# New work tables, a reordered prologue and constant products on TensorE in a token-embedding, attention and ternary feed-forward block

## What was changed

The tables FIRST, FULL and FULL_2 have their items in other slots (LAST is as before). The prologue's items after `fro` are in another order. The two products of query pair 1 go to the banks of `o_ps` instead of `m_ps`, and a new item `placed` empties the four query banks, two on ScalarE, two on VectorE inside `fold`. The branch value `wide` has a semaphore of its own, raised earlier in `fold`. TensorE, once the constants are made and the first four token tiles are in, multiplies `ones` by `ident` 24 times into `o_ps`. The diff, with the FULL table and the repeated wait lines cut:

```diff
@@ -54,29 +54,29 @@
...
-    3: [("xT", 0)], 4: [("xT", 1)], 5: [("xT", 2)], 6: [("xT", 3)], 7: [("proj", 0)], 8: [("proj", 1)],
...
-    34: [("xq", 6), ("v", 0), ("diag", 0)], 35: [("gq", 3), ("stat", 0)],
...
-    43: [("down", 3), ("v", 2), ("scale", 1)], 44: [("fold", 1)], 45: [("split", ("k", 0))],
...
-    59: [("gT", 7), ("split", ("q", 1))], 60: [("down", 7)], 61: [("stats", 1)], 63: [("norm", 1)],
...
+    0: [("xT", 0)], 1: [("xT", 1)], 2: [("xT", 2)], 3: [("xT", 3)], 4: [("qa", 0), ("q", 0)], 5: [("ka", 0)],
...
+    36: [("xq", 7), ("gT", 2), ("diag", 0), ("base", 0)], 38: [("split", ("k", 0))],
...
+    43: [("down", 1)], 44: [("up", 7), ("absq", 1)], 45: [("qrow", 1)],
...
+    57: [("down", 5), ("gq", 7)], 58: [("down", 6), ("stats", 1)], 59: [("va", 3)], 60: [("v", 3)],
+    61: [("gT", 7)], 62: [("norm", 1), ("down", 7)],
...
@@ -84,23 +84,22 @@
 
 
 FIRST = {
-    0: [("c.qa", 2)], 1: [("c.q", 2)], 2: [("c.qa", 3)], 3: [("c.q", 3), ("c.sq", 1)],
-    4: [("c.absq", 1), ("c.ka", 2)], 5: [("c.k", 2), ("c.fro", 1), ("c.qrow", 1)],
-    6: [("stats", 0), ("c.ka", 3)], 7: [("c.k", 3), ("c.sk", 1)], 8: [("c.diag", 1)],
-    9: [("c.stat", 1), ("norm", 0), ("xT", 0), ("xT", 1)],
-    10: [("c.scale", 1), ("c.fold", 1), ("xT", 2), ("xT", 3)], 11: [("c.split", ("k", 1))],
-    12: [("c.split", ("q", 1))], 13: [("wload", 0), ("ka", 0)], 14: [("k", 0)], 16: [("qa", 0), ("q", 0)],
-    17: [("ka", 1)], 18: [("k", 1)], 19: [("qa", 1), ("sk", 0)], 20: [("q", 1)], 21: [("qa", 2), ("sq", 0)],
-    22: [("wabs", 0), ("q", 2)], 23: [("qa", 3), ("absq", 0)], 24: [("q", 3), ("wsum", 0)],
-    25: [("ka", 2), ("sq", 1)], 26: [("k", 2), ("wsum", 1)], 27: [("qrow", 0), ("ka", 3)],
-    28: [("k", 3), ("absq", 1)], 29: [("sk", 1)], 31: [("tern", 0), ("load", 0)], 32: [("xsum", 0)],
-    33: [("fro", 0)], 36: [("wT", 0), ("fro", 1)], 37: [("wT", 1), ("base", 0), ("diag", 0), ("qrow", 1)],
-    38: [("tern", 1), ("stat", 0)], 39: [("va", 0), ("scale", 0), ("fold", 0)], 40: [("v", 0)],
-    41: [("diag", 1)], 42: [("stat", 1), ("scale", 1)],
-    43: [("wT", 2), ("fold", 1), ("split", ("k", 0)), ("gather", 0)], 44: [("va", 1)], 45: [("v", 1)],
-    46: [("va", 2)], 47: [("v", 2)], 48: [("va", 3), ("split", ("q", 0))], 49: [("v", 3)],
-    50: [("wT", 3), ("stage", 0), ("stats", 1)], 52: [("norm", 1)],
-    58: [("split", ("k", 1)), ("split", ("q", 1))],
+    0: [("c.ka", 2), ("c.k", 2)], 1: [("c.qa", 2)], 2: [("c.q", 2), ("stats", 0)], 3: [("c.ka", 3)],
+    4: [("c.k", 3)], 5: [("c.qa", 3), ("norm", 0)], 6: [("c.q", 3)], 7: [("xT", 0), ("c.sq", 1)],
+    8: [("c.absq", 1), ("xT", 1)], 9: [("c.fro", 1), ("c.sk", 1), ("c.qrow", 1)],
+    10: [("c.diag", 1), ("xT", 2)], 11: [("c.scale", 1), ("xT", 3)], 12: [("c.stat", 1)],
+    13: [("c.fold", 1), ("c.split", ("k", 1)), ("qa", 0), ("c.split", ("q", 1))], 14: [("q", 0)],
+    16: [("qa", 1)], 17: [("q", 1), ("xsum", 0)], 18: [("qa", 2)], 19: [("q", 2)],
+    20: [("wload", 0), ("qa", 3)], 21: [("q", 3), ("absq", 0)], 22: [("qrow", 0)], 23: [("ka", 0)],
+    24: [("k", 0)], 25: [("ka", 1)], 26: [("load", 0), ("sq", 0), ("k", 1), ("sq", 1)], 27: [("ka", 2)],
+    28: [("k", 2)], 29: [("fro", 0)], 30: [("sk", 0), ("fro", 1), ("split", ("k", 0))], 31: [("base", 0)],
+    33: [("diag", 0)], 34: [("va", 0), ("absq", 1)], 35: [("v", 0)], 36: [("qrow", 1)],
+    37: [("wabs", 0), ("ka", 3)], 38: [("k", 3)], 39: [("stat", 0)], 40: [("va", 1), ("fold", 0)],
+    41: [("v", 1), ("sk", 1)], 42: [("wsum", 0)], 43: [("diag", 1), ("scale", 1), ("scale", 0)],
+    44: [("split", ("q", 0))], 45: [("split", ("k", 1))], 46: [("wsum", 1)], 47: [("stat", 1)],
+    48: [("tern", 0), ("va", 2)], 49: [("v", 2), ("stage", 0)], 50: [("gather", 0), ("va", 3), ("tern", 1)],
+    51: [("v", 3)], 52: [("wT", 0)], 53: [("fold", 1), ("wT", 1)], 54: [("wT", 2)],
+    55: [("split", ("q", 1)), ("wT", 3)], 58: [("stats", 1)], 59: [("norm", 1)],
 }
 
 
@@ -121,10 +120,11 @@
 PRE_ITEMS = table(("head_stats", 0, 0), ("head_norm", 0, 0), ("xT", 0, 0), ("xT", 2, 0), ("head_stats", 1, 0),
                   ("head_norm", 1, 0), ("k", 0, 0), ("q", 0, 0), ("xT", 1, 0), ("xT", 3, 0), ("xsum", 0, 0),
                   ("k", 1, 0), ("q", 1, 0), ("v", 0, 1), ("sq", 0, 1), ("absq", 0, 1), ("fro", 0, 1),
-                  ("split", ("k", 0), 1), *[("place", ("k", p, j), 1) for j in range(2) for p in range(2)],
-                  ("sk", 0, 1), ("v", 1, 1), ("qrow", 0, 1), ("v", 2, 1), ("scale", 0, 1), ("diag", 0, 1),
-                  ("v", 3, 1), ("stat", 0, 1), ("split", ("q", 0), 1), ("gather", 0, 1), ("fold", 0, 2),
-                  *[("place", ("q", p, j), 2) for j in range(2) for p in range(2)])
+                  ("sk", 0, 1), ("qrow", 0, 1), ("scale", 0, 1), ("diag", 0, 1), ("v", 1, 1),
+                  ("split", ("k", 0), 1), ("stat", 0, 1), *[("place", ("k", p, j), 1) for j in range(2) for p in range(2)],
+                  ("split", ("q", 0), 1), ("v", 2, 1), ("v", 3, 1),
+                  *[("place", ("q", 1, j), 2) for j in range(2)], *[("place", ("q", 0, j), 2) for j in range(2)],
+                  ("fold", 0, 2), ("placed", 0, 2), ("placed", 1, 2), ("gather", 0, 2))
 
 TAIL_ITEMS = table(*[("proj", t, 0) for t in range(NT)], ("rstd", 0, 0),
                    *[(name, range(t, t + 1) if name == "gelu" else t, n + 2)
@@ -419,8 +422,12 @@
         @block.tensor
         def _(pe):
             def setup():
+                pe.wait_ge(const_step, CONSTANTS)
+
+                pe.wait_ge(head_in[0], 16 * 4)
+                for n in range(24):
+                    nc.tensor.matmul(o_ps[:, n % 2, 0:P], ones[:], ident[:], start=True, stop=True)
                 pe.wait_ge(w_in, 16 * 4)
-                pe.wait_ge(const_step, CONSTANTS)
 
             def turn(t):
 
@@ -433,6 +440,18 @@
                                                gq[:, t % 2, k * P:(k + 1) * P], ident_bf[:])
                 last.then_inc(turn_full, 1)
 
+            def place_pair(arg, bank):
+
+                which, p, j = arg
+                w = 0 if which == "k" else 1
+                pe.wait_ge(setup_step, FILLS)
+                pe.wait_ge(part_ready, w + 1)
+                for c in range(2):
+                    last = nc.tensor.matmul(bank, place[:, w, c, p * P:(p + 1) * P].bitcast(F32R),
+                                            rings[w][c][:, j * HALF:(j + 1) * HALF].bitcast(F32R),
+                                            start=(c == 0), stop=(c == 1))
+                return last
+
             def products(name, arg, first):
 
                 if name in FIRST_HALF:
@@ -444,12 +463,15 @@
                     turn(it[1])
                 if it[0] not in UNITS_OF and it[0] not in FIRST_HALF:
                     return
-                u = base + first[it]
+                u = base + first.get(it, 0)
                 bank = m_ps[:, u % 2, :]
                 late = it[0].startswith(LATE)
                 name, arg, beta, key = named(it, b)
                 if name not in R_NAMES:
                     beta = b - 1
+                if arg == ("q", 1, 0) or arg == ("q", 1, 1):
+                    place_pair(arg, o_ps[:, arg[2], :]).then_inc(o_placed, 1)
+                    return
 
                 pair_of = ("xT", 2 + arg % 2 if b < 0 else 3) if name in ("q", "k") else None
                 needs = None if late else {"q": pair_of, "k": pair_of, "v": ("xT", 3), "qa": ("xT", 3), "ka": ("xT", 3),
@@ -521,15 +543,7 @@
                     nc.tensor.matmul(bank, ones[:], diag_of(beta, arg).rearrange("p c n -> p (c n)"),
                                      start=True, stop=True).then_inc(unit_full, 1)
                 elif name == "place":
-                    which, p, j = arg
-                    w = 0 if which == "k" else 1
-                    pe.wait_ge(setup_step, FILLS)
-                    pe.wait_ge(part_ready, w + 1)
-                    for c in range(2):
-                        last = nc.tensor.matmul(bank, place[:, w, c, p * P:(p + 1) * P].bitcast(F32R),
-                                                rings[w][c][:, j * HALF:(j + 1) * HALF].bitcast(F32R),
-                                                start=(c == 0), stop=(c == 1))
-                    last.then_inc(unit_full, 1)
+                    place_pair(arg, bank).then_inc(unit_full, 1)
                 elif name == "proj":
                     pe.wait_ge(o_norm, (beta + 1) * DT)
                     for k in range(DT):
@@ -576,6 +590,8 @@
                         pe.wait_ge(v_staged, b * NG + og // HALVES + 1)
                     if b * OGS + og >= 2:
                         pe.wait_ge(o_read, b * OGS + og - 1)
+                    else:
+                        pe.wait_ge(q_placed, og + 1)
                 for hh in range(GH):
                     last = nc.tensor.matmul(o_ps[32 * hh:32 * hh + 32, og % 2, :],
                                             vs[og // HALVES % 2][:, j, hh, :],
@@ -628,8 +646,8 @@
```

(69 more changed lines are left out.)

## The computation

```python
h = take(projection, idx)
h = h + attn(layernorm(h))          # 16 heads of 16; sim = -(q_row_2 - 2 q.k + k_col_2) / denom
h = h + ffn(layernorm(h))           # bitlinear (ternary weights, 8-bit rows), gelu, bitlinear
# in attn, per head:
q_row_2 = max(sum(abs(q), -1)) ** 2
k_col_2 = max(sum(abs(k), over tokens)) ** 2
denom = sqrt(sum(q * q)) * max(sum(abs(x), over tokens))
attn = softmax(sim); weighted = attn @ v; out = weighted @ W_proj + b_proj
```

## Where the time went without the edit

| | before |
|---|---|
| median of 3 runs | 863.4 us (861.02 to 863.54) |
| the profiled execution's own time | 861.15 us |
| its span | 859.4 us |
| TensorE (PE) busy | 736.0 us, 86% |
| ScalarE (ACT) busy | 563.3 us, 66% |
| VectorE (DVE) busy | 507.4 us, 59% |
| GpSimd (POOL) busy | 159.4 us, 19% |
| granted TensorE clock, mean | 0.932 |

### One profiled run, no edit

The page is one execution under the profiler, slowest core; times in us unless marked ns, Lnnn a source line. Parts: engine busy times, 40 slices in busy tenths (PEclk is TensorE's granted clock), DMA queues, the critical chain, the costliest instruction groups (busy, mean ns, idle before and its releaser), DMA issues.

```text
span 859.4 us, 12346 instructions
## 1 busy us (share of the span) xinstructions
PE 736.0 (86%) x4348; PEld 275.9 (32%) x4348; DVE 507.4 (59%) x1250; ACT 563.3 (66%) x584; POOL 159.4 (19%) x163
## 2 busy tenths in 40 slices
PE   1769797989997999999999999999899899955564
PEld 1332222333233333343333233433232223313232
DVE  6653824575513677868636887685046753704995
ACT  0216564867984677698876786897868889850331
POOL 5040030025101214071111140300102043002110
PEclk9989898999999999999999999999999899996655
DMA  3047087163846072726672635248556171011001
GB/s 105 12 126 110 8 262 126 23 105 120 154 126 108 2 113 60 112 55 158 136 147 64 98 74 81 47 114 147 124 110 99 26 143 31 15 36 52 1 0 50
DMA packets 31217, 74.75 MB, mean 87 GB/s; under 512 B 12452, under 2 KB 14116, under 8 KB 30636
## 3 DMA queue, kind: packets, MB, share of 16 engines
q1 hardware_dynamic: 26988, 64.43, 37.7%
q0 software_dynamic: 3072, 8.39, 3.5%
q10 hardware_dynamic: 1088, 1.05, 0.4%
HBM read 47.63 MB, written 21.76 MB: 81 GB/s over the span
## 4 chain that ended last, share of the span: by engine, by line
PE 52%; DVE 15%; ACT 12%; DMA 9%; issue 5%; SPq 4%; POOL 2%; DVEq 0%; ACTq 0%; POOLq 0%
PE o_ps L580 18%; PE s_ps L639 13%; ACT probs L715 8%; PE m_ps L489 5%; PE m_ps L536 4%; DMA sums<-o_sb 3%; DMA hid<-in_L_ffn_W 3%; DVE hid L1297 3%; PE m_ps L566 2%; PE m_ps L498 2%; DMA inv_dram<-sums 2%; PE m_ps L551 2%; PE m_ps L559 2%; ACT hid L701 1%; DMA parts_dram<-work 1%
## 5 line engine op out<-in xcount | busy, mean ns | idle before, releaser
L715 ACT ACTIVATE probs<-s_ps 128x1024 f32<-128x1024 f32 x512 | 491.7, 1023 | 165.4 <-PE s_ps L639 164.3
L580 PE MATMUL o_ps<-probs,vs 128*32 128x512 f32 x2048 | 277.6, 615 | 0.6 <-ACT probs L715 0.6
L639 PE MATMUL s_ps<-qh,kh 64*128 64x512 f32 x1024 | 215.4, 475 | 14.4 <-ACT probs L715 12.5
L639 PEld LDWEIGHTS s_ps<-qh,kh 64*128 64x128 f32 x1024 | 87.1, 188 | 183.2 <-ACT probs L715 146.9
L489 PE MATMUL m_ps<-xT,wqkv 128*128 128x512 f32 x128 | 70.9, 662 | 2.5 <-ACT xT L680 1.4
L580 PEld LDWEIGHTS o_ps<-probs,vs 128*32 128x32 f32 x2048 | 40.6, 108 | 82.7 <-issue 81.1
L1297 DVE SCALAR_TENSOR_TENSOR hid<-m_ps,sx,b_row 128x512 f32<-128x512 f32 x64 | 45.2, 745 | 17.6 <-PE m_ps L551 16.7
L946 POOL TENSOR_TENSOR h<-h,b_row 128x256 f32<-128x256 f32 x32 | 23.3, 729 | 168.3 <-DVE xq L1257 165.9
L536 PE MATMUL m_ps<-wp,attn 128*128 128x256 f32 x128 | 36.8, 431 | 19.9 <-POOL attn L962 19.9
L1118 DVE TENSOR_SCALAR qk<-m_ps,bqk 128x512 f32<-128x512 f32 x30 | 22.3, 747 | 45.5 <-PE m_ps L489 45.5
L953 POOL COPY vs<-vn 128x512 f32<-128x512 f32 x16 | 9.9, 621 | 198.3 <-PE o_ps L580 133.8
(11 more groups left out here) (147 smaller groups left out, 698.9 us busy)
## 6 DMA issues: line engine op xcount, KB each, us to landing
parts_dram<-work SPq DMA_DIRECT2D x32, 512.0 KB
qh<-parts_dram SPq DMA_DIRECT2D x90, 128.0 KB
kh<-parts_dram SPq DMA_DIRECT2D x30, 256.0 KB
attn<-o_sb SPq DMA_DIRECT2D x64, 64.0 KB, 2.4
a_div<-inv_dram SPq DMA_DIRECT2D x64, 64.0 KB
out_h<-h SPq DMA_DIRECT2D x4, 1024.0 KB, 8.1
kh<-parts_dram SPq DMA_DIRECT2D x30, 128.0 KB
kh<-parts_dram SPq DMA_DIRECT2D x30, 112.0 KB
```

Of the source, the lines that this page charges most:

```text
L580: last = nc.tensor.matmul(o_ps[32 * hh:32 * hh + 32, og % 2, :], vs[og // HALVES % 2][:, j, hh, :], probs[:, s % 2, hh, :], start=(j == 0) ...
L639: last = nc.tensor.matmul(s_ps[:, n % 2, a, :], kh[g % 2][r, p, j * P:(j + 1) * P], qh[g % 2][r, p, half * HALF:(half + 1) * HALF], start= ...
L715: nc.scalar.activation(probs[:, s % 2, 2 * p:2 * p + 2, :], s_ps[:, n % 2, :, :], ACT.Exp).then_inc(exp_done, 1)
```

## A guess before measuring

One serial chain across TensorE, VectorE, ScalarE and GpSimd bounds the kernel until the first scores, then nearly TensorE. 863.4 - 10.5 (prologue with warm products) - 4 (tables) = 848.9; predicted 849 us, 80% range 839 to 859.

## Timing with the edit

Run time went down by 5.1%.

The changed kernel takes 820.26 us (median of 4 runs, 818.51 to 821.47) against 863.47 us (4 runs, 861.02 to 867.46): a ratio of 0.9494, with a 95% interval of 0.9452 to 0.9535. It is 43.2 us faster, three times what was forecast.

The account below looks back on a forecast made before the run.

Parts of the forecast that it names:

- The tables: In the rounds, the 5.9 us weight-sums wait and 3.7 us second-normalisation wait should mostly go; counted at 4 us.
- the new waits that the prediction expected: In the rounds, part of the 5.9 and 3.7 us waits comes back as new waits, leaving 4 us.
- TensorE is nearly the bound behind the first scores: From the first scores on, TensorE is nearly the bound: 104.51 of 110 us busy from 340 us.
- The constant products: At TensorE's start, 24 products of about 0.21 us cost 5.0, end near 15.6, before the normalised tokens.
- The saving on the products behind them: First eight 128x512 products at the faster pace: 3.0 us saved, of which 2.6 reach the chain.
- The reordered prologue: Before the first scores, statistics put ahead bring them from 61.9 to about 54: 8 us, 10.5 with warm products.
- The way to slower: New tables place products where VectorE or ScalarE isn't ready: 19 us against 14.5 saved, 868 us; slower overall 0.07.

## Afterwards

### Why the prediction was wrong

Direction and cause were in it, but the time was not: 849 us was forecast, with a range of 839 to 859, and 820.3 was measured. Before and after differ by 43.2 us, and the main cause is the new tables of the rounds. The kernel before with the two new tables alone, its prologue old and no constants, took 828.9 us against 862.3: 33.3 us. Putting the old table of round 0 back into the changed kernel cost 25.3 us, putting back the one of rounds 1 and 2 cost 8.7, and the prologue with the constants is the 8.7 us between the tables alone and the whole. These add up to 42.7 of the 43.2. The tables work by taking away TensorE's idle time and, with it, stretches at the lower clock: with the tables alone, TensorE idled for 22.7 us over the four rounds instead of 45.7, and was busy for 646.7 us instead of 655.7.

- **The tables, forecast at 4 us (the step that failed).** The prediction named the right two waits of TensorE, 5.9 us for the sums of the feed-forward weights and 3.7 us for the second tokens' normalisation, and then credited less than half of their 9.6 us, "as part comes back as new waits". Measured: 33.3 us. Three things were left out. First, those two are not the only waits: over the 256 slots of the kernel before, TensorE idles for 45.7 us, after for 21.3; waits ahead of the projections (8.0 us), ahead of products for the feed-forward and of the head statistics, and dozens of waits of up to 0.4 us for an Exp stood in the same trace. Of the 25.3 us that the old table of round 0 costs, 19.8 come in round 0 and 5.4 in the first quarter of round 1, where a wait of 3.6 us ahead of the first projection is back. Second, each of the two named waits was followed by a stretch at 1.2 GHz, in which four score passes took 1.22 us instead of 0.74; TensorE's busy time fell by 10.7 us in the same slots. With only the reading of the weights moved twelve or more slots later in the kernel before, the quarter of round 0 that held the 5.9 us wait took 43.3 us instead of 51.3, and the kernel 851.4 instead of 862.3, as the wait ahead of the first projection of round 1 fell from 4.6 to 0.6 us too. Third, the new waits that the prediction expected are small: two of 2.9 us.
- **What the first round gained, it kept.** That TensorE is nearly the bound behind the first scores was right: an earlier start of 6.5 us and the 20.3 us of round 0 are still there at the end.
- **The constant products, forecast at 0.21 us each and 5.0 in all.** They took 8.45 us, and delayed the transposes by 2.0. The mis-sized term is the unit: the first q and k products, which take 6.70 us before, are eight passes (MATMUL entries of the trace), and the program asks for four products of 512 columns there. A product of two f32 tiles stands as two passes: the 24 constant products are x48. At 0.21 us a pass that would be 10 us; the faster pace, which came 5.9 us after the first of them, made it 8.45. The saving on the products behind them was right (6.70 to 3.67 us, 3.0 forecast), but only 1.2 us of it reached the second group of products, where 2.6 were forecast. Without the constants the kernel took 823.0 us and its first Exp came 0.7 us later; by the intervals their worth is not told from nothing.
- **The reordered prologue, forecast at 8 us, or 10.5 with the warm products.** The first scores came 6.3 us earlier. The order of work was read rightly, and the statistics' columns start at 39.4 us instead of 49.4. The end was mis-sized: the 512-column product of the statistics took 2.04 us instead of 1.10, in a stretch whose granted clock was 0.66; the value tiles' products ended only at 50.7 and the chain of small operations behind them, which ends in the query column, took until 54.6. About 50.5 was forecast for it, warm products included.
- **The way to slower** (products placed where VectorE is not ready) did happen at slot 39 of rounds 1 and 2, with 2.9 us each, against 24.4 us of idle time taken away in all. VectorE was not ready there because its three operations for the diagonals took 4.96 us instead of 0.67, beside a GpSimd addition of 4.54 us that the new table puts in the same slot.

### What to carry to other kernels

When a table of work is changed, add up all of TensorE's idle time in the stretch it rules (length less busy time, by equal parts of the loop) before crediting the two or three longest waits; that is the pool the change can draw on, here 45.7 us. Price a wait of a few us with the stretch of lower clock behind it: read how long the same products take just after it and some us later. Count passes, not products, when a cost is taken from a row of f32 matmuls, and put warming products only where they end before the first real operand is there: here they ended 2.0 us after it. In each slot, look also at what GpSimd does while VectorE makes the operand of the next product: here such a meeting cost 2.9 us, twice.

### What the runs showed of the hardware

- Started cold, TensorE ran its 128-column passes 0.213 us apart and then 0.111 us apart. The change came 5.9 us after the first constant product, about 7 us after the first transpose in the kernel without constants and 8.7 us after it in the kernel before. The work of the last two was the same up to that point; the granted clock reads 1.00 throughout, so near the start of a trace the lower level is seen only in the durations.
- Behind a wait of 3.7 us the granted clock was 0.50 from 96 to 100 us, with TensorE busy throughout.
- While GpSimd's addition on 128x2048 f32 ran (4.54 us), a VectorE operation from `ident` to a 128x128 f32 tile, which takes 0.28 us elsewhere in the trace, took 4.57 us. In the kernel before, VectorE's 128x512 operations that read PSUM took their usual 0.74 us beside the same addition.
- The four writes of the last split halves, at the same slot 58 of the table, ended 6.1 us ahead of the reading of the sums in the changed kernel with these splits moved there (211.8 and 217.9 us), and right up to it in the kernel before (246.5): where an item of SyncE's queue falls against the slots depends on what the transfers ahead of it took.
